# The key mix of sequence 1 moved from VectorE to GpSimd, and the first scores reordered

## The diff under test

ScalarE writes a second scaled copy `xc1` of the transposed sequence 1 right behind `xm1`. GpSimd adds the two copies in three pieces, behind the scaling of the probabilities and ahead of `coef1`; VectorE's three mixing instructions go. The wait for `xe_ready` moves along with the mix. At the beginning TensorE takes the first scores in another order, two runs of `keep_clock` go, and the transposes of the feed-forward weights come behind the first three scores.

```diff
+        xc1, xk1 = sb("xc1", [C, T]), sb("xk1", [C, T])
...
+            def mix(pair):                      # on GpSimd
+                pool.wait_ge(xm_ready, pairs(pair))
+                pool.wait_ge(xe_ready, nth(pair, 1))
+                for p0, blocks, before_col in ((0, 1, 2 + P * (NJ - 1)), (1, 1, 1), (2, NJ - 2, 2 + P)):
+                    last = nc.gpsimd.tensor_tensor(xk1[:, P * p0:P * (p0 + blocks)], xc1[:, P * p0:P * (p0 + blocks)],
+                                                   xm1[:, before_col:before_col + P * blocks], ALU.add)
+                last.then_inc(xk_ready, 1)
...
                 normalize_probabilities(b, 1)
+                mix(c)
                 coef1(f)
...
                 normalize_probabilities(eighth, 1)
+                mix(seventh)
                 value_products(eighth, 0, 2)
...
                 coef4(seventh, 1)
+                mix(eighth)
                 last_scale4(0)
...
-            def mix(pair):                      # on VectorE
-                dve.wait_ge(xm_ready, pairs(pair))
-                dve.wait_ge(xe_ready, nth(pair, 1))
-                for p0, blocks, before_col in ((0, 1, 2 + P * (NJ - 1)), (1, 1, 1), (2, NJ - 2, 2 + P)):
-                    last = nc.vector.scalar_tensor_tensor(
-                        xk1[:, P * p0:P * (p0 + blocks)], xe[1][:, 2 + P * p0:2 + P * (p0 + blocks)], mu_col[:, 1:2],
-                        xm1[:, before_col:before_col + P * blocks], ALU.mult, ALU.add)
-                last.then_inc(xk_ready, 1)
...
                 nc.scalar.activation(xm1[:, 2:2 + T], at_ps[1][:, :, :].rearrange("p j t -> p (j t)"), ACT.Copy,
-                                     scale=one_minus_mu[:, 1:2]).then_inc(xm_ready, 1)
+                                     scale=one_minus_mu[:, 1:2])
+                nc.scalar.activation(xc1[:, :], at_ps[1][:, :, :].rearrange("p j t -> p (j t)"), ACT.Copy,
+                                     scale=mu_col[:, 1:2]).then_inc(xm_ready, 1)
...
                 keys(first, 1)
+                copy_queries(1)
                 queries(first, 1)
-                copy_queries(1)
-                transpose_ffn_weights()
-                keep_clock(free, 3)
                 pe.wait_ge(k_ready, nth(first, 1))
                 values(first, 0)
-                keep_clock(free, 5)
                 pe.wait_ge(pool_const, 7)
+                scores(first, 0, 1, 1)
                 scores(first, 0, 2, 0)
                 scores(first, 0, 0, 3)
-                scores(first, 0, 1, 1)
+                transpose_ffn_weights()
```

More of the change, by code:

```diff
@@ L114, in attention_ffn_block @@
         xm1 = sb("xm1", [C, 2 + T])
-        xk1 = sb("xk1", [C, T])
+        xc1, xk1 = sb("xc1", [C, T]), sb("xk1", [C, T])
         th = [sb(f"th{s}", [P, NJ, C]) for s in range(2)]
@@ L689, in slot @@
                 gate(c, 0)
-                mix(c)
                 value_products(b, 0, 1)
@@ L711, in end @@
                 invert_sum(eighth, 1)
-                mix(seventh)
                 value_products(eighth, 0, 1)
@@ L729, in end @@
                 gate(eighth, 0)
-                mix(eighth)
                 statistics_u(eighth, 0)
```

## What the kernel has to compute

```python
def attention(x):                       # x: (16, 512, 128)
    q, k, v = split(x @ W_qkv + b_qkv)  # per head, 8 channels
    a = where(mask, q @ k.T * 8 ** -0.5, -inf)
    return softmax(a) @ v @ W_proj + b_proj

def ffn(x):
    x_prev = shift_one_token(x)         # zero ahead of the first token
    xr = mu_r * x + (1 - mu_r) * x_prev
    xk = mu_k * x + (1 - mu_k) * x_prev
    return sigmoid(xr @ W_r) * (square(relu(xk @ W_k)) @ W_v)

x = x + layernorm(attention(layernorm(x)))
x = x + layernorm(ffn(layernorm(x)))
```

## Baseline

| | before |
|---|---|
| median of three runs | 313.38 us |
| profiled execution: its own time / its span | 313.47 us / 311.7 us |
| granted TensorE clock, mean over the span | 0.992 |
| TensorE matmul busy | 289.0 us (93%) |
| VectorE busy | 272.1 us (87%) |
| GpSimd busy | 224.2 us (72%) |
| ScalarE busy | 218.8 us (70%) |
| chain that ended last | TensorE 57%, ScalarE 29%, VectorE 5%, GpSimd 4% |

### Profiler output for the unedited kernel

The page is one execution under the profiler, slowest core; times in us unless marked ns, Lnnn a source line. Parts: engine busy times, 40 slices in busy tenths (PEclk is TensorE's granted clock), DMA queues, the critical chain, the costliest instruction groups (busy, mean ns, idle before and its releaser), DMA issues.

```text
span 311.7 us, 6646 instructions
## 1 busy us (share of the span) xinstructions
PE 289.0 (93%) x2213; PEld 225.5 (72%) x2213; DVE 272.1 (87%) x743; ACT 218.8 (70%) x610; POOL 224.2 (72%) x330
## 2 busy tenths in 40 slices
PE   7789999899998999899989999899989999999980
PEld 7456796488857795688749785789658884898770
DVE  5895999989998999989998999899998989697165
ACT  1341725986889679985898678966998578829870
POOL 5363595489966998499857997599839995484631
PEclk9999999999999999999999999999999999999996
DMA  6120030000130003100310013000110011000003
GB/s 168 72 99 1 2 135 3 0 1 2 74 130 0 4 7 130 67 0 0 135 67 0 0 67 124 11 0 0 67 67 0 0 67 67 2 0 2 2 1 135
DMA packets 7218, 13.33 MB, mean 43 GB/s; under 512 B 1312, under 2 KB 2080, under 8 KB 7200
## 3 DMA queue, kind: packets, MB, share of 16 engines
q1 hardware_dynamic: 5216, 8.85, 8.1%
q10 hardware_dynamic: 1984, 4.26, 3.7%
HBM read 4.72 MB, written 4.19 MB: 29 GB/s over the span
## 4 chain that ended last, share of the span: by engine, by line
PE 57%; ACT 29%; DVE 5%; POOL 4%; issue 2%; DMA 1%; DVEq 0%; POOLq 0%; ACTq 0%
PE at_ps L1029 21%; ACT yn L845 5%; ACT xn L854 5%; PE xk_ps L991 5%; ACT xn L767 4%; PE ff_ps L1085 4%; PE q_ps L997 4%; PE sc_ps L1022 4%; ACT un L767 3%; ACT prob L801 3%; PE at_ps L968 3%; PE xk_ps L1002 3%; POOL ln_rstd L401 3%; PE xk_ps L986 2%; PE at_ps L1054 2%; DVE x L642 2%
## 5 line engine op out<-in xcount | busy, mean ns | idle before, releaser
L241 POOL TENSOR_TENSOR pv<-probT,v_sb 128x512 f32<-128x512 f32 (+3 forms) x118 | 98.1, 873 | 6.0 <-ACT probT L805 5.8
L591 DVE SCALAR_TENSOR_TENSOR qk<-q_ps,b_col,k_sb 128x256 f32<-128x256 f32 (+6 forms) x178 | 95.0, 609 | 2.3 <-PE q_ps L997 0.8
L1029 PEld LDWEIGHTS at_ps<-ident,pv 128*128 128x128 f32 x640 | 72.5, 141 | 18.2 <-issue 14.2
L1029 PE MATMUL at_ps<-ident,pv 128*128 128x128 f32 x640 | 79.3, 273 | 0.1
L231 DVE TENSOR_TENSOR pv<-sc_ps,v_sb 128x512 f32<-128x512 f32 (+3 forms) x74 | 43.2, 647 | 0.0
L393 POOL TENSOR_TENSOR ln_rstd<-ln_var,minus_half 128x4 f32<-128x4 f32 x16 | 16.1, 1009 | 33.2 <-ACT xn L854 33.2
L1013 PE MATMUL sc_ps<-qk,head_sum 128*32 128x512 f32 (+1 forms) x384 | 37.8, 526 | 0.0
L420 POOL TENSOR_TENSOR prob<-prob,inv 128x640 f32<-128x640 f32 x16 | 20.5, 1291 | 16.1 <-DVE inv L611 16.1
L854 ACT ACTIVATE xn<-x,negm_c 128x128 f32<-128x128 f32 x64 | 24.9, 391 | 6.9 <-DVE x L642 6.9
L330 POOL TENSOR_TENSOR ln_rstd<-ln_veps,minus_half 128x4 f32<-128x4 f32 (+1 forms) x23 | 27.7, 1204 | 1.8
L845 ACT ACTIVATE yn<-at_ps,eps_share 128x128 f32<-128x128 f32 x64 | 22.6, 364 | 8.8 <-PE at_ps L1054 8.8
(11 more groups left out here) (116 smaller groups left out, 605.2 us busy)
## 6 DMA issues: line engine op xcount, KB each, us to landing
x_sb<-in_L_attn_x SPq DMA_DIRECT2D x16, 256.0 KB, 3.0
x_res<-x_sb ACTq DMA_DIRECT2D x8, 512.0 KB, 2.9
out<-o_sb SPq DMA_DIRECT2D x7, 512.0 KB, 2.8
out<-o_sb SPq DMA_DIRECT2D x2, 256.0 KB, 2.3
w_qkv<-in_L_attn_W_qkv SPq DMA_DIRECT2D x1, 192.0 KB, 4.5
w_proj<-in_L_attn_W_proj SPq DMA_DIRECT2D x1, 64.0 KB, 4.8
bp_all<-in_L_attn_b_proj ACTq DMA_DIRECT2D x1, 64.0 KB, 5.6
w_ffn<-in_L_ffn_W_r SPq DMA_DIRECT2D x1, 64.0 KB, 4.5
```

The lines of the kernel that those rows point to most:

```text
L241: last = nc.gpsimd.tensor_tensor(pv[s][:, n, js:js + blocks, :].rearrange("p j (h d) -> p (j h) d", d=DH), probT[s][:, w, jt * H:(jt + blo ...
L591: last = nc.vector.scalar_tensor_tensor(qk[s][:, n, jt, pt], source[:, jt, pt], b_col[:, 0:1], k_sb[s][:, js, ps], ALU.add, ALU.mult)
L1029: done = nc.tensor.matmul(at_ps[s][:, jt, :], pv[s][:, m, js, :], ident2[:, P - a:2 * P - a], start=opens and jt == 0, stop=closes and jt ...
```

## Measured

New time over old: 1.0556, so slower.

The changed kernel takes 330.54 us, the median of four runs (330.48 to 331.47), beside 313.37 us for the kernel before. The ratio is 1.0556, with a 95% interval of 1.0542 to 1.0569: 17.2 us slower. The profiled execution spans 328.8 us, against 311.7 us.

What follows compares the result with a forecast made beforehand. The prediction took each slot to be bound by the loop through the next pair's coefficients, normalization and queries. It summed 313.4 + 16.8 (six slots) - 2.1 (start) + 0.5 (end) = 328.6 us, range 323.0 to 332.5.

Steps and rivals of the forecast that it cites:

- The path: In a slot: GpSimd's coefficients for the next pair, ScalarE's normalization at 170.62 us, then TensorE's queries at 175.20 us.
- The delay of a slot: GpSimd's mix ahead of the coefficients: they release ScalarE at about 173.7 us instead of 170.62, 3.1 us later.
- What a slot gives back: In each slot, about 0.2 us from VectorE losing the mix, plus a little slack, comes off the 3.1 us.
- the forecast of 2.8 us a slot: Net cost of the delay in each of six slots, 16.8 us in all.
- The sooner start: At the beginning, without fillers and with the query copy ahead, first scores end about 2.1 us sooner; all later work follows.
- The end: At the end, the last mix costs a second copy and slower additions before the last keys: plus 0.5 us.
- The other outcome that was named: Later ScalarE and TensorE waits swallow the delay, leaving the sooner first scores: 311.3 us; faster by over 0.2% got 0.07.

## Looking back

### Why the prediction was right

The main cause stands in the order of GpSimd's work. The mix was put ahead of the coefficients of the next pair, and ScalarE's normalization, and through it the queries of TensorE, wait for those coefficients. With the mix moved behind the coefficients and everything else left as changed, the kernel took 316.12 us instead of 330.54: 14.4 us hang on that one place. The path was the one forecast in four of the six slots: counted from the scaling of the probabilities, the queries began at 12.84 us instead of 9.88, behind ScalarE's later work. In the two slots with the lower clock the chain ran through GpSimd's value products and TensorE instead.

**The delay of a slot, forecast as 3.1 us.** This step was right in its parts. The second copy was to push the transposed sequence back by 0.57 us; it holds ScalarE from 173.67 to 174.24, 0.57 us. The three additions were taken as 1.4 us; they took 1.38. ScalarE was to start normalizing 3.1 us later; counted from the scaling of the probabilities it started at 8.45 us instead of 5.30, 3.15 us later, and stood idle for 3.11 us ahead of it. The additions alone do not make that: GpSimd stands still for 1.78 us first, until the transposed sequence is written. Without its wait for that sequence, with all the work kept, it stood still for 0.73 us and the kernel took 321.92 us, so 8.6 of the 14.4 us were 1.05 us of standing still a slot and what followed from it, the clock included. The Trainium skill's page "GPSIMD Engine Reference", section 3.1 "Elementwise — side-by-side cycle accounting", gives an addition of two tensors on GpSimd 1.96 times VectorE's time at 2,048 columns. By that the mix of 1.00 us on VectorE would take 1.96 us on GpSimd, an estimate. The trace has 1.38 us, for a plain addition where VectorE's instruction also scaled, and for pieces of 128 and 256 columns; the measurement decides.

**What a slot gives back, taken as 0.3 us.** Of the delay of 3.1 us, 0.2 was to come back because VectorE is rid of the mix, and a little as slack. Slots at full clock took 37.12 us against 34.18: 2.94 us more, so they gave back 0.2 us, and the forecast of 2.8 us a slot was 0.14 too low. VectorE's next products began 4.75 us after the scaling of the probabilities instead of 4.92, 0.17 sooner, as forecast. Whether the slot's 0.2 us come from that was not separated. Over the whole span VectorE is busy for 5.6 us less (272.1 to 266.5), far more than the slots show as gain.

**The clock, which the sum left out.** This is the step that was missing, and the largest error. The delay opens a gap of 2.15 us in which TensorE waits for the first value product, and behind it the granted clock was 0.52 in one of the slots, the lower of its two levels for nearly all of that stretch, and the same twelve matmuls took 2.76 instead of 1.53 us. Two of the six slots took 38.1 to 38.2 us for it. With the gap filled by eight unused matmuls the clock stayed at 1.00, all slots took 37.1 us, and the kernel 328.42 us: 2.1 us of the loss were the clock. The Trainium skill's "TensorE: Matmul & The Clock Gate", Part 1 "The HAM clock gate", states that the clock gate follows how busy the engine has been, with 1.2 and 2.4 GHz as its two rates. The trace agrees on the two levels: behind the gap the twelve matmuls took 1.80 times as long (2.76 / 1.53) in the slot with the lower clock as in one with the upper.

**The sooner start, forecast as 2.1 us.** Right in its direction, too small. With the new order of the first scores alone the kernel took 310.43 us against 313.34: 2.9 us, which is what VectorE's first maximum gained in the trace (24.64 against 27.57 us). The forecast let the first scores end 2.1 us sooner, which is what the two runs of fillers took that went (0.83 + 1.28 us). The last of them ended 2.95 us sooner (24.56 against 27.51). TensorE also no longer stood idle for 0.87 us ahead of the weights' transposes, which would make up the rest; that was not tested alone. All of the gain lasted to the end.

**The end, forecast as 0.5 us more.** The stretch from the last scaling of probabilities to the end grew by 0.37 us. The reason given, a second copy and slower additions ahead of the last keys, holds only in part: TensorE waits 0.58 us for the last mix there, but with the second copy and the mix left on VectorE the same stretch grew by more, 1.04 us (44.96 against 43.92 us with the new start alone). So the move of the additions bought something at the end, and the nearness of 0.5 is in part luck.

The sum: 328.6 us was forecast and 330.54 measured. The slots were forecast at 16.8 us, the start at -2.1 and the end at 0.5; in the spans they are 19.67, -2.94 and 0.37. The errors partly cancel, which is luck: the slots cost 2.9 us more than forecast (about 0.8 because they gave back less, 2.1 from the clock), and the start gave 0.8 us more. The other outcome that was named, 311.3 us with the delay swallowed by later waits, did not come about: the slots kept 2.94 of 3.15 us.

The 20.1 us that the move of the mix costs divide by runs so: 2.4 us for the second copy alone (312.80 - 310.43), 3.3 us more when GpSimd adds behind the coefficients instead of VectorE mixing (316.12 - 312.80), and 14.4 us for the place ahead of them. In the traces those 3.3 us are 4.2 us more in the six slots (210.57 against 206.38) and 0.7 us less behind them. How they divide between value products that start later and keys that start later was not separated.

### What to carry to other kernels

Before work is moved to an engine that has room by its busy share, look at what stands behind it in that engine's written order and who waits for that: here 1.38 us of additions, and a wait that was not theirs to spend, held up coefficients that ScalarE, and behind it TensorE, wait for. A moved instruction brings its waits along; ask of each wait whether the new operands still need it, and put what waits late behind what is wanted early. A new gap on TensorE can cost twice, as a wait and, in two of six slots here, as a lower clock behind it.

### What the runs showed of the hardware that was not expected

The same idle time of 2.15 us ahead of the same matmuls, in six equal slots, was followed by the lower clock in two of them and not in the four others. With the gap at 1.11 us (the run without the wait for the transposed sequence) or filled down to 0.37 us, no slot was long: six took 216.45 us and 222.69 us, 36.1 and 37.1 us each. One of the four timings of the changed kernel was 0.9 us longer than the others, at a lower mean clock (331.47 us and 0.977, against 330.48 to 330.56 us and 0.982 to 0.984), about what one more long slot would add; that run was not traced. What tells the two slots from the four is not settled by these runs.
